# Pipelined norms, the key split moved into the first local attention, and other places for the fetches of keys and weights

**Profile.** The page is one execution under the profiler, slowest core; times in us unless marked ns, Lnnn a source line. Parts: engine busy times, 40 slices in busy tenths (PEclk is TensorE's granted clock), DMA queues, the critical chain, the costliest instruction groups (busy, mean ns, idle before and its releaser), DMA issues. The chain is left out here.

```text
span 8541.2 us, 172516 instructions
## 1 busy us (share of the span) xinstructions
PE 6926.0 (81%) x67522; PEld 4373.3 (51%) x67522; DVE 5185.9 (61%) x9517; ACT 3617.2 (42%) x5713; POOL 1668.5 (20%) x1871
## 2 busy tenths in 40 slices
PE   7457578888846999998986999993888487869997
PEld 4236256665633666664554666661443255525555
DVE  4422588888445777752225777753887566664444
ACT  1222456666543666662223666663222244432221
POOL 0000110100032222220002222221444222213332
PEclk6667689989957999999987999996999688889998
DMA  0010111011084444430013444430000477710000
GB/s 10 21 34 0 25 26 29 20 22 31 12 231 127 105 105 106 106 80 30 0 25 81 105 105 105 105 82 11 1 0 0 101 141 142 147 28 5 5 5 8
DMA packets 608218, 495.90 MB, mean 58 GB/s; under 512 B 263066, under 2 KB 503634, under 8 KB 605810
## 3 DMA queue, kind: packets, MB, share of 16 engines
q1 hardware_dynamic: 599174, 482.33, 24.4%
q10 hardware_dynamic: 8400, 4.58, 0.2%
HBM read 420.96 MB, written 65.32 MB: 57 GB/s over the span
## 5 line engine op out<-in xcount | busy, mean ns | idle before, releaser
L3050 DVE TENSOR_REDUCE L_xattn_mx<-L_xattn_pm 128x1 f32<-128x386 f32 (+2 forms) x4096 | 2098.7, 571 | 656.6 <-PE L_xattn_pm L2914 653.5
L3020 ACT ACTIVATE L_xattn_E<-L_xattn_sc 128x800 f32<-128x800 f32 (+2 forms) x1664 | 1329.4, 837 | 885.2 <-PE L_xattn_sc L2957 694.4
L2914 PE MATMUL L_xattn_pm<-L_xattn_k,L_xattn_qb 128*128 128x386 bf16 (+2 forms) x4096 | 1233.7, 354 | 226.7 <-issue 122.3
L2957 PE MATMUL L_xattn_sc<-L_xattn_QS,L_xattn_KS 128*128 128x200 bf16 (+4 forms) x9728 | 1080.3, 242 | 47.8 <-ACT L_xattn_E L3020 45.3
L2942 PE MATMUL L_xattn_po<-L_xattn_E,L_xattn_v 128*9 128x100 f32 (+4 forms) x32768 | 927.7, 254 | 0.4 <-ACT L_xattn_E L3020 0.3
L2957 PEld LDWEIGHTS L_xattn_sc<-L_xattn_QS,L_xattn_KS 128*128 128x128 bf16 (+2 forms) x9728 | 710.8, 101 | 422.1 <-issue 221.1
L2942 PEld LDWEIGHTS L_xattn_po<-L_xattn_E,L_xattn_v 128*9 128x9 f32 (+4 forms) x32768 | 671.1, 93 | 225.8 <-issue 168.8
L2914 PEld LDWEIGHTS L_xattn_pm<-L_xattn_k,L_xattn_qb 128*128 128x128 bf16 (+1 forms) x4096 | 398.3, 106 | 587.0 <-DVE L_xattn_mx L3050 312.4
L3020 ACT ACTIVATE L_xattn_E<-L_xattn_sc,L_xattn_biasT 128x800 f32<-128x800 f32 (+1 forms) x384 | 354.0, 926 | 375.7 <-PE L_xattn_sc L2957 372.4
L2864 POOL COPY L_xattn_v<-L_xattn_kv 128x1408 f32<-128x1408 f32 x96 | 130.4, 1358 | 1897.7 <-PE L_xattn_po L2942 1897.5
L235 DVE TENSOR_TENSOR l1f_h<-l1f_sg,l1f_u 128x400 f32<-128x400 f32 x256 | 145.6, 571 | 392.0 <-PE l1f_u L210 351.7
(11 more groups left out here) (611 smaller groups left out, 12058.6 us busy)
## 6 DMA issues: line engine op xcount, KB each, us to landing
L_xattn_KS<-kparts SPq DMA_DIRECT2D x576, 361.0 KB
L_xattn_kv<-in_ctx_dram SPq DMA_DIRECT2D x96, 704.0 KB
kparts<-skeys_part SPq DMA_DIRECT2D x32, 1083.0 KB
L_xattn_k<-kparts SPq DMA_DIRECT2D x96, 361.0 KB
skeys_kc<-in_ctx_dram SPq DMA_DIRECT2D x32, 704.0 KB
L_xattn_QS<-L_xattn_qparts SPq DMA_DIRECT2D x768, 12.5 KB
L_xattn_KS<-L_xattn_ownparts SPq DMA_DIRECT2D x384, 25.0 KB
l1a_kdram<-l1a_kd SPq DMA_DIRECT2D x64, 117.2 KB
```

The costliest lines, as they stand in the source:

```text
L2914: nc.tensor.matmul(pm[bank][0:r, 0:width], qb16[p][:, w * WQ:w * WQ + r], k16[p][:, 0 if own else w // (H // 2), cols], start=True, stop=T ...
L2957: ins = nc.tensor.matmul(sc[n % 2][0:r, at:at + GC], KS[p][:, g, first[j]:first[j] + r], QSw[p][:, g * GC:(g + 1) * GC], start=True, stop= ...
L3020: nc.scalar.activation(E[n % NE][0:r, :].rearrange("s (e w) -> s e w", e=2), src, ACT.Exp, bias=0.0 if own else biasT[0:r, j, bass.ds(b, 1 ...
L3050: nc.vector.reduce_max(mx[p][0:r, w, c:c + 1], pm[bank][0:r, 0:min(KW, KEYS - c * KW)], AX).then_inc(z["emptied"], 1)
```

**Starting point.**

| what | us |
|---|---|
| median of three runs (lowest, highest) | 8546.73 (8531.17, 8547.7) |
| the profiled execution, its span | 8542.92, 8541.2 |
| loop of the first local attention | 59.3 to 261.6 |
| the norm after it | 262.4 to 283.9 |
| issue of the 103 fetches of layer 0's feed-forward weights | 477.4 to 526.4 |
| their transposes and copies | 528.0 to 550.7 |
| preparation of layer 1's cross attention | 2604.8 to 2676.8 |

**Reference program.**

```python
def _layernorm(x, axis=-1, eps=1e-05):
    m = jnp.mean(x, axis=axis, keepdims=True)
    v = jnp.var(x, axis=axis, keepdims=True)
    return (x - m) / jnp.sqrt(v + eps)

# layer 0, self attention: 16 heads, a window of 7 keys
idx = jnp.arange(l)[:, None] + jnp.arange(WIN)[None, :]
Kw, Vw = Kp[:, :, idx], Vp[:, :, idx]
scores = jnp.einsum('bhld,bhlwd->bhlw', Q, Kw) / np.float32(np.sqrt(DH))
attn = jax.nn.softmax(scores, axis=-1)
fw = attn * conn                      # conn: 7 weights a head, from a small MLP
fw = fw / (fw.sum(axis=-1, keepdims=True) + 1e-09)
out = jnp.einsum('bhlw,bhlwd->bhld', fw, Vw)

# order of the layers
x = _layernorm(x + _L0_attn_ref(x, ...))
x = _layernorm(x + _L0_xattn_ref(x, ctx_2048, ...))
x = _layernorm(x + _L0_ffn_ref(x, ...))
x = _layernorm(x + _L1_attn_ref(x, ...))
x = _layernorm(x + _L1_xattn_ref(x, ctx_2048, ...))   # keys: ctx_2048[..., :128]
...
x = _layernorm(x + _L3_xattn_ref(ctx_2048, x, mask_BxS2_ik0, L3_xattn_b))
x = _layernorm(x + _L3_ffn_ref(x, ...))
```

**Change tried.**

`norm_pass` is written out group by group: six buffers for the centred groups, TensorE centres three groups ahead, ScalarE squares two ahead. `split_keys` is gone as a stage. Its work is cut into 96 thirds of a batch, twelve to a slot, and put into the engines' streams of the first local attention; the copy out of PSUM moves from VectorE to ScalarE, with one PSUM bank. The layer-0 feed-forward weights are fetched in a block of their own before `l0_xattn`; at their former place only the transposes are left, copied by VectorE and ScalarE in turns. In `cross` the keys and values of the first two batches are fetched at the start, and the stacked keys after the stores of all groups.

```diff
+def norm_pass(nc, k, tag):
+        NC_ = 6
...
+            def center(g):
+                if g >= NC_:
+                    pe.wait_ge(scaled, g - NC_ + 1)
+                nc.tensor.matmul(ps_c[g % NC_][:, 0:GT], k["center"][:], x(g), start=True, stop=True).then_inc(centered, 1)
+            def variance(g):
+                pe.wait_ge(squared, g + 1)
+                if g >= 2:
+                    pe.wait_ge(logged, g - 1)
+                nc.tensor.matmul(ps_v[g % 2][:, 0:GT], k["mean"][:], sq[g % 2][:], start=True, stop=True).then_inc(summed, 1)
+            for g in range(3):
+                center(g)
+            for g in range(NG):
+                variance(g)
+                if g + 3 < NG:
+                    center(g + 3)
...
+def fetch_ahead(nc, k, s, src):
+    k["nat"], k["nat_in"], k["nat_src"] = s.sb("nat", [128, len(src), 128]), s.sem("nat_in"), src
+    with nc.Block() as block:
+        @block.sync
+        def _(sp):
+            for n, w in enumerate(src):
+                sp.dma_start(k["nat"][0:w.shape[0], n, 0:w.shape[1]], w).then_inc(k["nat_in"], 16)
...
@@ l0_attn: TensorE
+            def turn_keys(u):
+                b, n = u // KN, u % KN
+                if n == 0:
+                    pe.wait_ge(keys_in[b % 2], 32 * (b // 2 + 1))
+                if u:
+                    pe.wait_ge(keys_kept, u)
+                for j in KG[n]:
+                    r, at = tiles[j], (j - KG[n][0]) * 128
+                    ins = nc.tensor.transpose(kbank[:, at:at + r], kc[b % 2][0:r, j, :], k["ident"][0:r, 0:r])
+                ins.then_inc(keys_turned, 1)
...
+                    turn_keys(PTS * t + j)
...
+                    turn_keys(PTS * t + W + j - 3)
@@ l0_attn: ScalarE
+            def keep_keys(u):
+                if 0 <= u < B * KN:
+                    b, n = u // KN, u % KN
+                    act.wait_ge(keys_turned, u + 1)
+                    if n == 0 and b >= 2:
+                        act.wait_ge(left, b - 1)
+                    nc.scalar.activation(kT[b % 2][:, KG[n][0] * 128:KG[n][0] * 128 + w], kbank[:, 0:w], ACT.Copy).then_inc(keys_kept, 1)
+                    if n == KN - 1:
+                        act.wait_ge(keys_kept, u + 1)
+                        if b >= 2:
+                            act.wait_ge(parts_out[b % 2], 16 * (b // 2))
+                        nc.scalar.activation(part[b % 2][:, 0, :], kT[b % 2][:], ACT.Copy).then_inc(high, 1)
+                b = (u - 4) // KN
+                if u >= 4 and (u - 4) % KN == 0 and b < B:
+                    act.wait_ge(left, b + 1)
+                    nc.scalar.activation(part[b % 2][:, 1, :], rest[b % 2][:], ACT.Copy).then_inc(middle, 1)
@@ l0_attn: VectorE
+            def leave_keys(u):
+                b = (u - 3) // KN
+                if u >= 3 and (u - 3) % KN == 0 and b < B:
+                    dve.wait_ge(high, b + 1)
+                    if b >= 2:
+                        dve.wait_ge(low, b - 1)
+                    nc.vector.tensor_tensor(rest[b % 2][:], kT[b % 2][:], part[b % 2][:, 0, :], ALU.subtract).then_inc(left, 1)
@@ l0_attn: GpSimd and SyncE
+            for b in range(B):
+                pool.wait_ge(middle, b + 1)
+                nc.gpsimd.tensor_tensor(part[b % 2][:, 2, :], rest[b % 2][:], part[b % 2][:, 1, :], ALU.subtract).then_inc(low, 1)
...
+            def fetch(b):
+                if b >= 2:
+                    sp.wait_ge(keys_turned, KN * (b - 1))
+                sp.dma_start(kc[b % 2][:, 0:FT, :], ctxd[b, 0:FT * 128, 0:D].rearrange("(j p) c -> p j c", p=128)).then_inc(keys_in[b % 2], 16)
+                sp.dma_start(kc[b % 2][0:TAIL, FT, :], ctxd[b, FT * 128:S, 0:D]).then_inc(keys_in[b % 2], 16)
+            fetch(0)
+            fetch(1)
+            for b in range(B):
+                sp.wait_ge(low, b + 1)
+                sp.dma_start(k["kparts"][b].rearrange("n d s -> d n s"), part[b % 2][:]).then_inc(parts_out[b % 2], 16)
+                if b + 2 < B:
+                    fetch(b + 2)
@@ cross
+                        for b in range(2):
+                            keys16_in(sp, b, b)
+                            values_in(sp, b, b)
                         sp.wait_ge(made, 1)
...
                     for g in range(NG):
-                        if g == 4:
-                            for b in range(2):
-                                keys16_in(sp, b, b)
-                                values_in(sp, b, b)
-                            sp.wait_ge(cleared, 1)
-                            for n in range(len(SLOTS)):
-                                stack_keys_in(sp, 0, 0, n)
                         sp.wait_ge(low, NSRC * (g + 1))
                         for m, (src, dst) in enumerate(sources):
                             sp.dma_start(dst.rearrange("n d t -> d n t")[:, :, cols(g)], parts[g % 2][:, m]).then_inc(out, 16)
+                    sp.wait_ge(cleared, 1)
+                    for n in range(len(SLOTS)):
+                        stack_keys_in(sp, 0, 0, n)
@@ decoder
+        l0_attn(nc, k, a)
+        norm_pass(nc, k, "norm0")
+        with ExitStack() as ahead:
+            fetch_ahead(nc, k, Stage(nc, ahead, "l0fw"), l0_ffn_weights(a))
+            l0_xattn(nc, k, a)
+            norm_pass(nc, k, "norm1")
+            l0_ffn(nc, k, a)
```

More of the change, by code:

```diff
@@ L44, in setup @@
     return k
[L47 to L93, removed]
@@ L169, in _, with x, square, scale @@
                 nc.vector.tensor_copy(dst, turned[n // W % 2][0:i, n % W * 128:n % W * 128 + o]).then_inc(copied, 1)
+def norm_pass(nc, k, tag):
+    xT = k["xT"]
+    with ExitStack() as ctx:
+        s = Stage(nc, ctx, tag)
+        NC_ = 6
+        ps_c, ps_v = [s.ps(f"c{p}") for p in range(NC_)], [s.ps(f"v{p}") for p in range(2)]
+        sq, rs = [[s.sb(f"{n}{p}", [128, GT]) for p in range(2)] for n in ("sq", "rs")]
+        centered, squared, summed, logged, rooted, scaled = [s.sem(n) for n in ("centered", "squared", "summed", "logged", "rooted", "scaled")]
+        block = ctx.enter_context(nc.Block())
+        def x(g):
+            return xT[:, g * GT:(g + 1) * GT]
+        @block.tensor
+        def _(pe):
+            def center(g):
[13 more added lines that the diff above has]
+                    center(g + 3)
+        @block.scalar
+        def _(act):
+            def square(g):
+                act.wait_ge(centered, g + 1)
+                if g >= 2:
+                    act.wait_ge(summed, g - 1)
+                nc.scalar.activation(sq[g % 2][:], ps_c[g % NC_][:, 0:GT], ACT.Square).then_inc(squared, 1)
+            nc.scalar.preload_act_table_set("natural_log_exp_and_others")
+            square(0)
+            square(1)
+            for g in range(NG):
+                act.wait_ge(summed, g + 1)
+                if g >= 2:
+                    act.wait_ge(scaled, g - 1)
+                nc.scalar.activation(rs[g % 2][:], ps_v[g % 2][:, 0:GT], ACT.Ln, bias=k["eps"][:]).then_inc(logged, 1)
+                act.wait_ge(logged, g + 1)
+                nc.scalar.activation(rs[g % 2][:], rs[g % 2][:], ACT.Exp, scale=-0.5).then_inc(rooted, 1)
+                if g + 2 < NG:
+                    square(g + 2)
+        @block.vector
+        def _(dve):
+            def scale(g):
+                dve.wait_ge(rooted, g + 1)
+                nc.vector.tensor_tensor(x(g), ps_c[g % NC_][:, 0:GT], rs[g % 2][:], ALU.mult).then_inc(scaled, 1)
+            for g in range(NG):
+                scale(g)
@@ new lines, in fetch_ahead, with transpose_fetched, group, _ @@
+def fetch_ahead(nc, k, s, src):
[5 more added lines that the diff above has]
+                sp.dma_start(k["nat"][0:w.shape[0], n, 0:w.shape[1]], w).then_inc(k["nat_in"], 16)
+def transpose_fetched(nc, k, tag, dsts):
+    W, NB = 4, 4
+    nat, src = k["nat"], k["nat_src"]
+    with ExitStack() as ctx:
+        s = Stage(nc, ctx, tag)
+        bank = [s.ps(f"bank{p}") for p in range(NB)]
+        turned, copied = s.sem("turned"), [s.sem(f"copied{p}") for p in range(2)]
+        NG_ = -(-len(dsts) // W)
+        block = ctx.enter_context(nc.Block())
+        def group(g):
+            return range(g * W, min((g + 1) * W, len(dsts)))
+        @block.tensor
+        def _(pe):
+            pe.wait_ge(k["nat_in"], 16 * len(dsts))
+            for g in range(NG_):
+                if g >= NB:
+                    pe.wait_ge(copied[g % 2], sum(len(group(x)) for x in range(g % 2, g - NB + 1, 2)))
+                for n in group(g):
+                    o, i = src[n].shape
+                    ins = nc.tensor.transpose(bank[g % NB][0:i, n % W * 128:n % W * 128 + o], nat[0:o, n, 0:i], k["ident"][0:o, 0:o])
+                ins.then_inc(turned, 1)
+        @block.vector
+        def _(dve):
+            for g in range(0, NG_, 2):
+                dve.wait_ge(turned, g + 1)
+                for n in group(g):
+                    o, i = src[n].shape
+                    nc.vector.tensor_copy(dsts[n], bank[g % NB][0:i, n % W * 128:n % W * 128 + o]).then_inc(copied[0], 1)
```

(124 more changed lines are left out.)

**Effect.** Change in run time: +0.28%.

The kernel with the change takes 8566.22 us in the median (8546.13 to 8586.28), the kernel before 8543.13 us (8528.45 to 8566.61), 20 runs each. The ratio is 1.0028, with an interval from 1.0021 to 1.0034: slower by 23 us. The profiled execution took 8573.34 us, with a span of 8571.6 us.

What follows compares the result with a forecast made beforehand. The new loop's order was taken as the bound: thirty batches of 17.5 us plus some 40 us make 565 us, 363 more; less 299 us saved (236, 33, 24, 6), 64 us slower: 8608 us, between 8535 and 8670 us.

Steps and rivals of the forecast that it cites:

- The serial chain of a batch: First local attention's loop: the fetch of batch b+2 waits for batch b's low part, making 17.5 us a batch.
- the two ends: First local attention's loop: some 40 us at its start and end, added to thirty batches' 525 us.
- The stage that goes: Key-split stage before layer 1's cross attention: deleting it saves 236 us.
- The weights: Layer-0 feed-forward weights: their issue on SyncE is moved, not hidden; 6 us saved.
- The norms: Eleven norms, 22 us each: pipelined, bound by about 1.7 us of TensorE a group; about 33 us saved.
- The cross attentions: Three cross attentions: their stores no longer queue behind the keys; some 24 us saved.
- The way to the other side: First local attention's loop: fetch lands sooner, 14.6 us a batch, loop grows 276 us, kernel about 8524 us; faster 0.14.

**Why the prediction was right in its direction and wrong in its size.**

**The main cause.** Moving the key split into the first local attention costs more than it saves. The loop of that attention grew from 202 to 553 us, while the stage that went had taken 236 us. With the split put back as a stage, and everything else left as changed, the kernel takes 8444.5 us, 116 us less than with the whole change. Most of the loop's growth is waiting and not work: its engines wait for one another in a ring. With the fetch of the next keys put ahead of the wait for the low part of an older batch, the same instructions take 344 us, 209 us less, and the kernel 8349.05 us. The other 142 us of the growth are still there in that kernel. They hold TensorE's added work, 273 us busy instead of 190, and the waits that are left.

**The serial chain of a batch.** The prediction said 17.5 us a batch, with the fetch held behind the low part and the low part behind the next batch's second third. The trace shows 17.24 us over 30 batches and the same order. This was right. The loop was forecast to grow by 363 us; it grew by 351, 8 of the 12 us from the period and 4 from the two ends.

**The stage that goes.** 236 us, as forecast: without it, layer 1's cross attention begins 236 us sooner after the norm ahead of it.

**The weights.** The prediction said that their issue is moved and not hidden. So it was: the stage behind the fetches starts 49.2 us later than it did, while the feed-forward part is 60.5 us shorter. The net, 11 us instead of the forecast 6, holds 9 us from the transposes and copies, which fell from 22.8 to 13.8 us.

**The norms: the step that failed.** The prediction put a pipelined group at about 1.7 us of TensorE and the gain at 3 us of a norm's 22 us, 33 us in all. Eight groups of 1.7 us are 13.6 us, so its 3 us also count some 5 us that it doesn't name. In the trace of the kernel after a group takes 1.45 us, set by ScalarE's three activations in a row, and the eleven norms became 54.6 us shorter, 12.7 to 14.7 us each instead of 18.0 to 19.4. With the old norms put back alone the kernel was about 62 us slower, with some 16 us of uncertainty. A group 0.25 us shorter than assumed, in 88 groups, is 22 us, which is all that the term lacked. Where the 1.7 us came from isn't on record. It fits the merged line of the norm before (270.63 us), which counts the variances of two groups from the first start to the last end: 1.70 us for two, 0.85 each, and a group has two such matmuls. Back to back they start only 0.67 us apart, 1.34 us a group, so TensorE could keep up with ScalarE.

**The cross attentions.** Forecast 24 us, because their stores no longer queue behind the keys; their preparations became 10.7, 9.7 and 7.3 us shorter, 27.7 us in all. What follows the preparation in layer 3 took 780.0 us before and 791.7 us after, but 768.0 to 778.0 us in the profiles of the four other kernels, which have the same code there. So one execution doesn't settle whether the change costs or gives anything in that part.

**The sum.** The forecast was 363 - 299 = 64 us slower. Four terms erred towards a slower kernel, the norms by 22, the loop by 12, the weights by 5 and the cross attentions by 4 us, and none of the others erred the other way, so about 21 us are left. In the profiled execution the rest of layer 3 adds 12 us, for which the forecast had no term; in the medians the kernel is 23 us slower. The range held the time, since the two largest terms, the loop's growth and the stage that went, were nearly right or right. But 64 us is a small difference of large terms, and the norms' error alone is more than half of the 41 us by which the forecast missed. The way to the other side that was named, a fetch that lands sooner because its queue is empty, wasn't there: the store goes out just ahead of each fetch, and from its issue to the turned keys it took 8.07 us in the mean of 30 batches, where the forecast had 8.13. With the fetch put ahead of the store, it took 5.21 us from the fetch's issue, and the kernel 8463.83 us, faster than before.

**What to carry to other kernels.**

When a stage is folded into another stage's in-order streams, look for the ring before adding up busy times: follow one buffer from its fetch through every wait back to the fetch that refills it, with the place at which each engine reaches its part, and compare that with the time that the receiving loop takes for the same share of its own work. A fetch should wait only for what frees its buffer; put behind a wait for a later result, it makes a serial chain out of two buffers. An engine that issues in one order adds the waits ahead of the fetch to it: even in the fastest of these kernels 22 of 30 fetches stood behind the store of an older batch. And a block of fetches that ends in a barrier takes its issue time along wherever it is put, here 49 us for 103 fetches. What a merged line of a timeline says of one instruction has to be read from the distance of two starts.

**What the runs showed of the hardware.**

A large transfer ahead of a fetch on the same queue delays both the landing and the issue. The second, small part of the fetch (18 KB, line L782) takes 1.3 to 2.1 us to issue behind the 1083 KB store and the fetch's 704 KB part, over 2 us in 22 of 30 batches, and 0.3 to 0.7 us in the kernel with the store put behind the fetch. It needn't be a store: at the loop's start, where the second fetch follows the first at once, the same part takes 2.0 us. With the store ahead, the keys are turned 8.07 us after the store's issue and 7.66 us after the fetch's own; with the store behind, 5.21 us after the fetch's issue (means of 30 batches). The Trainium skill, page "DMA: Bandwidth & Descriptors", section "Queues, rings and completion order", states that on each DMA engine descriptors are consumed in ring order. The two runs agree with it as far as the landing shows, which comes 2.4 us later behind the store; when the transfers start wasn't read from the traces.

A VectorE instruction stretched when GpSimd worked beside it. The product in the softmax (`l0a_ec`) took 0.62 us in every slot before and 2.98 us in every slot after. The tile view of the kernel after, then of the one before, and the timeline of after where it first happens:

```profile
L727 DVE TENSOR_TENSOR l0a_ec<-l0a_e,l0a_connB x8: 2978/2982/2984, 95.7 to 579.5; 100x448 f32<-100x448 f32 x8
```

```profile
L608 DVE TENSOR_TENSOR l0a_ec<-l0a_e,l0a_connB x8: 615/616/625, 75.0 to 243.3; 100x448 f32<-100x448 f32 x8
```

```profile
95.24 2.92 POOL L774 TENSOR_TENSOR l0a_part<-l0a_rest,l0a_part 128x1444 bf16<-128x1444 f32 x1 [13.38 <-ACT l0a_part L675]
...
95.66 2.98 DVE L727 TENSOR_TENSOR l0a_ec<-l0a_e,l0a_connB 100x448 f32<-100x448 f32 x1 [11.09 <-ACT l0a_e L655]
```

It ends 0.48 us after GpSimd's subtraction (98.64 and 98.16 us), as if nearly all of it had been done behind that. With the split put back as a stage, where GpSimd does nothing in this loop, it takes 0.62 us again. The Trainium skill, page "SBUF — State Buffer", section "Summary: rules for kernel authors", states that where VectorE has two SBUF inputs and GpSimd reads SBUF, the second to issue waits until the first is finished. The trace agrees. It wasn't tried what these 2.4 us a slot cost. They aren't all hidden: in seven of the eight slots of the kernel after TensorE's next long wait was for VectorE's product `l0a_pv`, which VectorE makes behind the stretched one (who waited for what: us in total, times, longest):

```profile
PE l0a_po L598 <- DVE l0a_pv L713: 26.9, 8, 4.3
```

TensorE's granted clock went with the waits in the three kernels that have the split in this loop. Its two levels are 1.2 and 2.4 GHz. As a mean over the loop it was 0.60 of the full one in the kernel after, 0.65 with the fetch ahead of the store and 0.71 with the fetch ahead of the wait for the low part, where TensorE waited 202, 122 and 18 us for the keys. The same 1136 matmuls were busy 315, 292 and 273 us. So the stalled loop's own work was longer too, by about 43 us between the first and the last of these. Waits aren't all that the clock goes by: before, with TensorE busy 94% of the loop, it was 0.72.
